# A softplus in one function, three chunks of each layer norm a stage earlier, experts' weights kept in the on-chip memory, and scan rings counted in halves of a step

## What was changed

- Softplus is one ACT function (`ACT.Softplus`) on each half chunk, reading the accumulator; relu, absolute value, exponential, logarithm and the correction are gone. The products `delta * u` are made by DVE for one chunk at a time. The negated `A` and the diagonal of `D` are made near the stage's start.
- Of each layer norm but the first, chunks 0 to 2 are normalised at the end of the stage before (`ahead`), after their last addition; only chunk 3 is left to the stage that reads it.
- The experts' weights are loaded into tensors that live through the whole program, in the queue of other late weights in the first stage, and both expert stages read them. The two indices of the best experts are found by comparisons and a maximum rather than by an index search.
- In the scan, decays and states lie in a ring of three halves of a step (four before), and the products read by PE in one buffer for each half (two before). The carried value is copied for each half. Loops of the scan and expert stages are unrolled.

The diff, cut to its core:

```diff
...
-    def __init__(self, m, g, x, xn, xT, turned, rounds=1, w=None):
+    def __init__(self, m, g, x, xn, xT=None, turned=None, rounds=1, w=None, first=0, last=NC):
         self.g, self.x, self.xn, self.xT, self.turned, self.rounds, self.w = g, x, xn, xT, turned, rounds, w
-        self.bn = m.sb("bn_stats", [P, NT, 6])
-        self.mean_var = m.sb("mean_var", [P, NT, 2])
-        self.var_eps = m.sb("var_eps", [P, NT])
-        self.rstd = m.sb("rstd", [P, NT])
+        self.first, self.last = first, last
+        self.bn, self.mean_var, self.var_eps, self.rstd = g.norm
...
+    def at(self, c, r):
+        return self.rounds * (c - self.first) + r
+    def here(self, c):
+        return self.first <= c < self.last
...
         STEPS = NC + 3
         items = []
-        for s in range(STEPS):
+        for s in range(NC + 1):
             items += [("u", s, h) for h in range(NH2) if s < NC]
-            items += [("dt", s - 3, h) for h in range(NH2) if s >= 3]
-            items += [("xd", s - 2, 0)] if 2 <= s < NC + 2 else []
-            items += [("gate", s - 1, h) for h in range(NH2) if 1 <= s <= NC]
-        late = {"u": 0, "gate": 1, "xd": 2, "dt": 3}
-        reader = {"u": raw_copied, "xd": xd_ready, "dt": relu_done, "gate": gate_ready}
+            items += [("xd", s - 2, 0)] if s >= 2 else []
+            items += [("gate", s - 1, h) for h in range(NH2) if s >= 1]
+        items += [("dt", c, h) for c in range(2) for h in range(NH2)]
+        items += [("xd", NC - 1, 0)]
+        items += [("dt", c, h) for c in range(2, NC) for h in range(NH2)]
+        reader = {"u": raw_copied, "xd": xd_ready, "dt": delta_ready, "gate": gate_ready}
...
+            def softplus(c):
+                for h in range(NH2):
+                    act.wait_ge(made, product_made("dt", c, h))
+                    act.activation(delta[:, h, chunk(c)], bank("dt", c, h), ACT.Softplus,
+                                   bias=w["dt_b"][:, h:h + 1]).then_inc(delta_ready, 1)
             act.wait_ge(w.loaded, w.full)
...
+                if s == NC + 1:
+                    softplus(0)
...
-                if s == NC + 1:
-                    act.wait_ge(abs_done, NC)
-                    act.activation(neg_a[:, :, :], w["a_log"][:, :, :], ACT.Exp).then_inc(a_exp, 1)
-                    act.activation(e[:, :, halves[0]], e[:, :, halves[0]], ACT.Exp, scale=-1.0).then_inc(exp_done, 1)
-            act.wait_ge(abs_done, NH2 * NC)
-            act.activation(e[:, :, halves[1]], e[:, :, halves[1]], ACT.Exp, scale=-1.0).then_inc(exp_done, 1)
-            act.wait_ge(conv, tap(NC - 1, CONV - 2, NH2 - 1))
-            for n, half in enumerate(halves):
-                act.wait_ge(exp_done, n + 1)
-                act.activation(ln[:, :, half], e[:, :, half], ACT.Ln, bias=1.0).then_inc(ln_done, 1)
-        def lost_in_rounding(eng, n):
-            half = halves[n]
-            eng.wait_ge(rounded, n + 1)
-            eng.tensor_tensor(t[:, :, half], e[:, :, half], t[:, :, half], ALU.subtract).then_inc(lost[n], 1)
-            eng.wait_ge(lost[n], 1)
-            eng.wait_ge(relu_done, NC * (n + 1))
-            eng.tensor_tensor(delta[:, :, half], delta[:, :, half], t[:, :, half], ALU.add).then_inc(lost[n], 1)
-        def times_u(eng, n):
-            eng.wait_ge(delta_ready, n + 1)
-            eng.tensor_tensor(du[:, :, halves[n]], delta[:, :, halves[n]], u[:, :, halves[n]], ALU.mult).then_inc(du_ready, 1)
-        def round_sum(dve, n):
-            half = halves[n]
-            dve.wait_ge(exp_done, n + 1)
-            dve.tensor_scalar(t[:, :, half], e[:, :, half], 1.0, 1.0, ALU.add, ALU.subtract).then_inc(rounded, 1)
+            softplus(1)
+            second(NC - 1)
+            softplus(2)
+            softplus(3)
...
+                    dve.wait_ge(a_exp, 1)
+                    link(dve.tensor_scalar(neg_a[:, :, :], neg_a[:, :, :], -1.0, None, ALU.mult))
+                    for h in range(NH2):
+                        link(dve.tensor_scalar(diag_d[:, h, :], g["ident"][:, :], w["d"][:, h:h + 1], None, ALU.mult))
...
-                if s >= 3:
-                    c = s - 3
-                    for h in range(NH2):
-                        dve.wait_ge(abs_done, NH2 * c + h + 1)
-                        dve.tensor_scalar(delta[:, h, chunk(c)], bank("dt", c, h), w["dt_b"][:, h:h + 1], 0.0,
-                                          ALU.add, ALU.max).then_inc(relu_done, 1)
-                if s == NC + 1:
-                    round_sum(dve, 0)
-            dve.wait_ge(a_exp, 1)
-            link(dve.tensor_scalar(neg_a[:, :, :], neg_a[:, :, :], -1.0, None, ALU.mult))
-            for h in range(NH2):
-                link(dve.tensor_scalar(diag_d[:, h, :], g["ident"][:, :], w["d"][:, h:h + 1], None, ALU.mult))
-            round_sum(dve, 1)
-            lost_in_rounding(dve, 1)
-            for n, half in enumerate(halves):
-                dve.wait_ge(ln_done, n + 1)
-                dve.wait_ge(lost[n], 2)
-                dve.tensor_tensor(delta[:, :, half], delta[:, :, half], ln[:, :, half], ALU.add).then_inc(delta_ready, 1)
-            times_u(dve, 1)
+            for c in range(NC):
+                dve.wait_ge(delta_ready, NH2 * (c + 1))
+                dve.tensor_tensor(du[:, :, chunk(c)], delta[:, :, chunk(c)], u[:, :, chunk(c)], ALU.mult).then_inc(du_ready, 1)
...
-        decay = [m.sb(f"decay{s}", [P, NH2, SCT]) for s in range(2)]
-        state = [m.sb(f"state{s}", [P, NH2, SCT]) for s in range(2)]
-        read = [m.sb(f"read{s}", [P, NH2, SCT]) for s in range(2)]
+        decay = [m.sb(f"decay{s}", [P, SCT]) for s in range(3)]
+        state = [m.sb(f"state{s}", [P, SCT]) for s in range(3)]
+        read = [m.sb(f"read{s}", [P, SCT]) for s in range(2)]
...
+        def time(q, first=0, last=SCT):
+            return slice(q // NS * SCT + first, q // NS * SCT + last)
+        def half(q, h):
+            return (NH2 * q + h) % 3
...
+            for q in range(STEPS):
+                if q + 1 < STEPS:
+                    rows(q + 1)
+                if q % NS == 0 and q:
+                    pe.wait_ge(gated, NH2 * (q // NS))
+                    skip(q // NS)
+                sum_states(q)
...
+            def step(q):
                 for h in range(NH2):
-                    dve.wait_ge(b_ready, q * NH2 + (h + 1))
-                    dve.tensor_tensor(drive[:, h, :], du[:, h, k * SCT:(k + 1) * SCT], drive[:, h, :],
-                                      ALU.mult).then_inc(drive_ready, 1)
-                at_least(dve, carried, q, q - 1 if k + 1 < NSC else NS * (NSC - 1))
+                    dve.wait_ge(rows_spread, NH2 * q + h + 1)
+                    dve.tensor_tensor(drive[:, h, :], du[:, h, time(q)], drive[:, h, :], ALU.mult).then_inc(drive_ready, 1)
                 for h in range(NH2):
-                    dve.wait_ge(drive_ready, q * NH2 + (h + 1))
-                    dve.wait_ge(decay_ready, q * NH2 + (h + 1))
-                    at_least(dve, read_ready, q, q * NH2 + (h - 3))
-                    dve.tensor_tensor_scan(state[s][:, h, :], decay[s][:, h, :], drive[:, h, :],
-                                           carry[:, h, ds(n, 1)], ALU.mult, ALU.add).then_inc(scanned, 1)
+                    if NH2 * q + h >= 3:
+                        dve.wait_ge(carried, min(NH2 * q + h - 2, NH2 * NS * (NSC - 1)))
+                    dve.wait_ge(drive_ready, NH2 * q + h + 1)
+                    dve.wait_ge(decay_ready, NH2 * q + h + 1)
+                    if NH2 * q + h >= 3:
+                        dve.wait_ge(read_ready, NH2 * q + h - 2)
+                    dve.tensor_tensor_scan(state[half(q, h)][:, :], decay[half(q, h)][:, :], drive[:, h, :],
+                                           carry[:, h, q % NS:q % NS + 1], ALU.mult, ALU.add).then_inc(scanned, 1)
...
+            for q in range(STEPS):
                 for h in range(NH2):
-                    pool.wait_ge(scanned, q * NH2 + (h + 1))
-                    if h == NH2 - 1 and k + 1 < NSC:
-                        pool.tensor_copy(carry[:, :, ds(n, 1)], state[s][:, :, SCT - 1:SCT]).then_inc(carried, 1)
+                    pool.wait_ge(scanned, NH2 * q + h + 1)
+                    if q // NS + 1 < NSC:
+                        pool.tensor_copy(carry[:, h, q % NS:q % NS + 1], state[half(q, h)][:, SCT - 1:SCT]).then_inc(carried, 1)
                     if h == 0:
-                        pool.wait_ge(c_loaded[s], r * 16 + 16)
-                    at_least(pool, summed, q, q * NH2 + (h - 3))
-                    pool.tensor_tensor(read[s][:, h, :], state[s][:, h, :], c_rows[s][:, :], ALU.mult).then_inc(read_ready, 1)
-            in_pairs(pool, step)
+                        pool.wait_ge(c_loaded[q % 2], 16 * (q // 2 + 1))
+                    if q:
+                        pool.wait_ge(summed, NH2 * (q - 1) + h + 1)
```

(85 more changed lines are left out.)

273 lines of the change are left out of this document (116 added, 157 removed).

## The computation

```python
x = x + mamba_0(_layernorm(x))       # selective scan, 256 channels x 16 states, then a small FFN
x = x + moe(_layernorm(x))           # 8 experts computed densely, top-2 weights from a softmax
x = x + attention_0(_layernorm(x))   # 16 heads of 8, causal; normalises its input a second time
x = x + moe(_layernorm(x))           # the same weights as the first time
x = x + mamba_1(_layernorm(x))
x = x + qlora_mlp(_layernorm(x))     # three inner blocks, each with its own layer norm
x = x + attention_1(_layernorm(x))   # alibi
x = x + qlora_mlp(_layernorm(x))     # the same weights as the first time
```

```python
xz = x @ in_proj_w.T
u, z = jnp.split(xz, 2, axis=-1)
u = jax.nn.silu(causal_dwconv(u, conv_w, conv_b))
x_dbl = u @ x_proj_w.T
dt, Bm, Cm = x_dbl[..., :8], x_dbl[..., 8:24], x_dbl[..., 24:]
delta = jax.nn.softplus(dt @ dt_proj_w.T + dt_proj_b)
A = -jnp.exp(A_log)
# per token: h = exp(delta * A) * h + delta * u * Bm;  y = sum over states of h * Cm
y = selective_scan(u, delta, A, Bm, Cm) + u * D
y = y * jax.nn.silu(z)
```

## Baseline

| | before |
|---|---|
| time, median of 3 runs | 2250.76 us (2249.52 to 2252.89) |
| the profiled execution's own time | 2255.21 us |
| its span in the profile | 2253.4 us |
| PE busy | 1847.1 us (82%) |
| DVE busy | 1723.9 us (77%) |
| ACT busy | 1102.9 us (49%) |
| POOL busy | 463.3 us (21%) |
| bytes moved by DMA | 96.50 MB, 43 GB/s over the span |

### Its profile

The page is one execution under the profiler, slowest core; times in us unless marked ns, Lnnn a source line. Parts: engine busy times, 40 slices in busy tenths (PEclk is TensorE's granted clock), DMA queues, the critical chain, the costliest instruction groups (busy, mean ns, idle before and its releaser), DMA issues. The chain is left out here.

```text
span 2253.4 us, 48041 instructions
## 1 busy us (share of the span) xinstructions
PE 1847.1 (82%) x18116; PEld 897.4 (40%) x18116; DVE 1723.9 (77%) x3657; ACT 1102.9 (49%) x2023; POOL 463.3 (21%) x342
## 2 busy tenths in 40 slices
PE   6377777999479999998699964777685999999957
PEld 2122235344235555554434321222342555555524
DVE  5999975555679999993655469999766899999745
ACT  5433322322328778787222263333152777887825
POOL 2566641000200000000100025766431000000012
PEclk9699998999769999999799987999886999999978
DMA  3121201000111222212100001212003132222110
GB/s 104 42 82 67 82 30 57 1 0 0 56 47 41 51 52 52 46 36 34 58 0 0 0 8 49 84 65 78 25 1 106 26 55 60 52 50 50 30 16 19
DMA packets 43053, 96.50 MB, mean 43 GB/s; under 512 B 14153, under 2 KB 18189, under 8 KB 41438
## 3 DMA queue, kind: packets, MB, share of 16 engines
q1 hardware_dynamic: 41694, 91.04, 15.7%
q10 hardware_dynamic: 1152, 2.64, 0.3%
HBM read 75.42 MB, written 17.04 MB: 41 GB/s over the span
## 5 line engine op out<-in xcount | busy, mean ns | idle before, releaser
L1805 ACT ACTIVATE a1hd_probs<-a1hd_ps_k 128x512 f32<-128x512 f32 (+3 forms) x640 | 302.2, 543 | 118.2 <-PE a1hd_ps_k L1703 79.1
L1805 ACT ACTIVATE a0hd_probs<-a0hd_ps_k 128x512 f32<-128x512 f32 (+3 forms) x640 | 302.3, 543 | 117.0 <-PE a0hd_ps_k L1703 79.8
L1685 PE MATMUL a0hd_ps_q<-a0hd_k_op,a0hd_q_op 72*32 72x512 bf16 (+3 forms) x2560 | 270.5, 368 | 27.9 <-DMA a0hd_k_op<-a_k_parts 18.1
L1685 PE MATMUL a1hd_ps_q<-a1hd_k_op,a1hd_q_op 84*32 84x512 bf16 (+3 forms) x2560 | 270.3, 368 | 27.8 <-DMA a1hd_k_op<-in_alibi_k 18.1
L1763 DVE TENSOR_REDUCE a0hd_maxes<-a0hd_ps_q 128x1 f32<-128x512 f32 x384 | 252.1, 685 | 24.8 <-PE a0hd_ps_q L1685 21.7
L1763 DVE TENSOR_REDUCE a1hd_maxes<-a1hd_ps_q 128x1 f32<-128x512 f32 x384 | 252.2, 685 | 24.6 <-PE a1hd_ps_q L1685 21.2
L1699 PE MATMUL a1hd_ps_k<-a1hd_q_op,a1hd_k_op 87*32 87x512 bf16 (+3 forms) x2560 | 262.5, 352 | 7.4 <-ACT a1hd_probs L1805 4.9
L1699 PE MATMUL a0hd_ps_k<-a0hd_q_op,a0hd_k_op 75*32 75x512 bf16 (+3 forms) x2560 | 262.2, 352 | 6.5 <-ACT a0hd_probs L1805 4.9
L1033 ACT ACTIVATE e_silu<-e_psg,e_me_b 128x512 f32<-128x512 f32 x128 | 87.9, 687 | 256.7 <-PE e_psg L947 256.7
L1146 DVE SCALAR_TENSOR_TENSOR e_mid<-e_psv,e_me_b,e_silu 128x512 f32<-128x512 f32 x128 | 95.8, 750 | 108.6 <-PE e_psv L949 104.8
L608 POOL TENSOR_TENSOR m1sc_read<-m1sc_state,m1sc_c_rows 128x1024 f32<-128x1024 f32 x64 | 150.1, 2356 | 76.8 <-DVE m1sc_state L580 51.5
(11 more groups left out here) (349 smaller groups left out, 3322.7 us busy)
## 6 DMA issues: line engine op xcount, KB each, us to landing
m0sc_c_rows<-m_c_rows SPq DMA_DIRECT2D x32, 512.0 KB, 3.5
m1sc_c_rows<-m_c_rows SPq DMA_DIRECT2D x32, 512.0 KB, 3.6
a_oT<-a_outputs SPq DMA_DIRECT2D x32, 256.0 KB
a0hd_q_op<-a_q_parts SPq DMA_DIRECT2D x16, 288.0 KB
a0hd_k_op<-a_k_parts SPq DMA_DIRECT2D x16, 288.0 KB
a_outputs<-a0hd_o_sb SPq DMA_DIRECT2D x256, 18.0 KB
a1hd_q_op<-a_q_parts SPq DMA_DIRECT2D x16, 288.0 KB
a1hd_k_op<-a_k_parts SPq DMA_DIRECT2D x16, 288.0 KB
```

The lines of the kernel that those rows point to most:

```text
L1685: last = pe.matmul(ps_q[32 * r:32 * r + 32, bank, 0:width], q_op[k % SLOT][0:NR, part(t, r)], k_op[k % SLOT][0:NR, kc * CH:kc * CH + width ...
L1805: act.activation(probs[:, n % PSLOT, 0:width], ps_k[:, n % KB, 0:width], ACT.Exp).then_inc(exp_done, 1)
```

## A guess before measuring

It took the softplus tail over ACT, DVE and POOL to set the end of each mamba's input stage, and DVE the scan's step. 2250.8 - 55 - 14 - 3 = 2179 us, range 2162 to 2202 us.

## Timing with the edit

New time over old: 0.9741, so faster.

The changed kernel takes 2191.76 us (median of 4 runs, 2189.87 to 2195.47) beside 2250.14 us for the kernel before (median of 4, 2248.82 to 2252.89). The ratio is 0.9741 with a 95% interval of 0.9724 to 0.9758: 58 us less. The forecast was 2179 us with a range of 2162 to 2202 us.

A forecast was written before the change was run, and what follows sets the result against it.

The forecast's parts named there:

- 55 us from the softplus: Mamba input stages: one softplus function turns the tail into an ACT chain, saving 55 us in the two mambas.
- 14 from the layer norms: All stages: norms done ahead remove PE's wait at a stage's start, 14 us in all, 8 at the first attention.
- 3 from the rest: Kept weights, the index search and unrolled loops act beside the path; given 3 us.
- The step that was mis-sized: Mamba input stage: last product ends near 60.3 us instead of 88.0, saving 27.5 us in each mamba.
- The 8 us at the first attention: First attention, which normalises twice and waits 13.8 us: norms ahead gain 8 us of the 14 there.
- The other 6 us: Remainder of the 14 us from norms ahead, for all stages other than the first attention.
- The other half of the step: Norm work is not gone: DVE does it at the end of the stage before, with little slack after some stages.
- the danger that was named: Scan: single read buffers make POOL wait for PE, adding 1.3 us to 64 steps, about 2262 us; slower: 0.03.

The follow-up runs named there:

- the kernel with the stand-in: The whole change with the sigmoid written where the softplus stands, against the changed kernel; 2186.95 us, ratio 0.9708 to the kernel before.
- the traces of two kernels: Whole change with sigmoid for softplus: all layer norms in place, 2209.94 us; norms in place in the two MLPs only, 2193.01 us.

## Looking back

### Why the prediction was right, and which of its terms were off

**The whole.** The forecast of 2179 us stood 13 us under the measured 2191.76, inside its range of 2162 to 2202. It was the sum of three terms: 55 us from the softplus, 14 from the layer norms, 3 from the rest. Measured with a stand-in for the softplus, they are 47.2, 23.0 and -6.0 us. All three were off, in both directions, and the errors partly cancelled. That the sum came so near is in part luck. The measured terms add up to the 64.1 us by which the kernel with the stand-in is faster; the change itself gained 58.4, and the 5 us between the two are not explained.

**The main cause.** The gain is made in mamba's input stage. With this stage alone changed (a sigmoid in the softplus's place, which has the same price), the kernel took 2203.94 us instead of 2251.09, 47.2 us less, where the whole change gained 58 us. Before, that stage ended in passes over all tokens on three engines, and its last product ended at 88.0 us in the first mamba; after, it ends at 60.1 us. From the last pair of activations of `u` on, this tail took 36.3 us, and takes 13.2 us in the first mamba and 16.9 in the second with the new input stage alone. The stage was changed as a whole: what the one function has in it, beside the earlier preparation of `A` and `D` and the products by chunk, is not measured apart.

**What in the old tail cost so much.** ACT was through with its last logarithm at 68.0 us, and the last 20 us before 88.0 were passes of DVE and POOL alone. These did not run side by side: a DVE pass of 2.29 us took 6.48 us beside a pass of POOL, and it ended 2.15 us after POOL's. With only the rounding correction left out of the kernel before (four passes of DVE and two of POOL), the time fell by 20.5 us to 2230.81 us, and the tail by 10.7 us in each mamba. With only the preparation of `A` and `D` moved out of the tail, the tail became just 1.0 us shorter in each mamba, as the passes behind them then met POOL instead (the whole fell by 3.5 us, in part by faster scans that the edit does not touch). How much of the 36.3 us is the stretching, and how much the passes' own time, is not separated. The Trainium skill ("SBUF — State Buffer", section "SBUF: two separate sides") says that POOL shares a pair of ports under an exclusive lock with DVE instructions that have two SBUF inputs (while POOL reads SBUF) or use a two-port mode: the one that comes second stands still until the first has finished. By that rule the trace agrees: a DVE pass with two SBUF inputs that started at 64.95 us beside a POOL pass ending at 69.28 us was done at 71.43 us.

**The step that was mis-sized: 27.5 us in each mamba.** The forecast had the last pair of activations of `u` start at 49.2 us in the first mamba and the last product end at 60.3, 27.5 us before the old 88.0 (27.7 by its own figures). The end was measured at 60.1, but by two errors that cancelled: the chain began at 46.6 us rather than 49.2, and had a wait for PE of 2.4 us in it that was not forecast. And not all of the 27.9 us between 88.0 and 60.1 was the change's. The traced execution of the kernel before came to that pair at 51.70 us, and one with the same instructions up to there (only the rounding correction was left out, further on) at 48.62. The start of the scan moved by 1.2 us less than the last product, as SyncE's last transfer now ends the stage. The second mamba was taken to be the same and is not. The new input stage alone gave 25.3 us in the first mamba's block and 21.7 in the second's, 47.2 us by the medians instead of 55. The timeline of ACT in the second mamba of the changed kernel shows its waits for PE in the tail:

```profile
1304.04 0.59 ACT L340 ACTIVATE m1in_xd<-m1in_acc 40x512 f32<-40x512 f32 x1 [3.33 <-PE m1in_acc L297]
...
1309.46 0.69 ACT L314 ACTIVATE m_delta<-m1in_acc,all_m_dt_b 128x512 f32<-128x512 f32 x1 [1.02 <-PE m1in_acc L302]
1311.17 0.69 ACT L314 ACTIVATE m_delta<-m1in_acc,all_m_dt_b 128x512 f32<-128x512 f32 x1 [1.02 <-PE m1in_acc L302]
```

Table loads explain little of the difference. The experts' stage ahead of it had left ACT with the table for silu, so the kernel before needed no load until the tail. The exponential of `A`, moved to the start, brings one in and the silu then needs another, 2.6 us together. But the first lies in a wait for PE, and with the new input stage alone ACT's copy of the third chunk's norm starts 18.35 us after the block before, instead of 17.93, so 0.4 us are left of the two. The first mamba had two such loads in both kernels. What weighs more is PE's clock, which was at half: the granted clock in the changed kernel, by stretch (busy us of PE, PEld, DVE, ACT, POOL, then the clock):

```profile
1295.00:1300.00 5.00, 5.00 (x11) 1.64 (x9) 0.15 (x1) 4.79 (x8) 2.29 (x2) 0.86 0.14 33
1300.00:1305.00 5.00, 5.00 (x7) 1.13 (x7) 1.23 (x1) 1.64 (x4) 0.00 (x0) 0.50 0.08 20
1305.00:1313.00 8.00, 6.13 (x8) 1.95 (x6) 3.66 (x3) 4.71 (x8) 2.59 (x2) 0.50 0.09 21
```

The last eight products for softplus took 7.19 us here and 4.27 us in the first mamba. ACT waited 3.33 us and twice 1.02 us for PE, 3.0 us more than the 2.39 us in the first mamba, where the tail (from the last pair of activations of `u` on) took 13.5 us; here it took 16.6. The Trainium skill ("ScalarE activation tables: per-element evaluation and per-set limits", section "What a function is on this engine") says that with the same operands every function costs the same and that two functions in different sets are one table load of 1283 ns apart. The trace agrees on both: a pair of softplus takes 1.27 us, a pair of absolute values took 1.26, and each load 1.28.

**The step that was undersized: 14 us from the norms.** With all norms put back in place the kernel took 2209.94 us instead of 2186.95, so they are worth 23.0 us. The 8 us at the first attention were right (8.2 by the traces). The other 6 us, for all other stages together, were too few: they came to about 15. With the norms of the two MLPs alone put back in place, the kernel took 2193.01 us, so these alone bring 6.1 us. The experts' blocks are 2.5 and 2.2 us shorter with all norms ahead. The forecast counted the waits of PE at the stages' heads less the moved work, and left out what a stage's head does to PE's clock. With the norms in place the last MLP ran with a granted clock of 0.65, 0.50 and 0.65 in three stretches of 10 us, and with the norms ahead with 0.73, 0.83 and 1.00. In this MLP the wait became shorter and the matmuls faster at once, and the block went from 63.5 to 55.1 us. PE's busy time fell from 49.1 to 46.6 us in it, so the clock can account for about 2.5 of the 8.4 us, and for about 4 of the 14.8 us in both MLPs. So it is a part of what was missing, and not the larger one; how the rest divides over the stages is not shown by runs of their own. The other half of the step, that the work is not gone but comes back in the stage before, was right: with the norms of the two MLPs put back, the MLPs grew by 14.8 us and the two blocks ahead of them shrank by 8.5 us. The wait of PE for these norms grew by 16.7 us (from 5.8 to 22.5), so the gain behind the barrier was no more than the wait removed.

**The step that had no ground: 3 us from the rest.** Kept weights, unrolled loops, the index search and the rings bring nothing in sum: the kernel with them and the new input stage, but without the norms ahead, took 2209.94 us, the one with the new input stage alone 2203.94. The intervals of the two ratios to the kernel before (0.979 to 0.9825 and 0.9765 to 0.9798) overlap by little, so a cost is likelier than the gain of 3 us. What the kept weights do is not separated from the loops.

**What held as forecast.** The scan is unmoved. Its step stays at 6.74 us, no scan waits, and the danger that was named, POOL held up by PE through the single read buffer, exists (37 us of POOL's waiting in the first scan) but never reaches DVE. The first scan stage is 2 us longer and the second 2 us shorter than before. In both kernels eight matmuls in the middle of each scan take either 5.4 or 6.7 us (3.7 in both scans of one other run), and the shorter time fell on the first mamba before and on the second after; the last eight of a scan vary alike, by 1 us.

### What to carry to other kernels

Before pricing passes that are divided between DVE and POOL, look whether their durations are those of the passes alone: where two SBUF-to-SBUF passes overlap in a timeline and one has twice its usual length or more, add up their lone durations as if they ran one after the other. Taking away a small pass can gain almost nothing there, as the next one then meets the other engine. Do not copy a stage's gain from its first occurrence to its second without looking at the granted clock of PE in both. Nor take the trace of one execution for the stage's length: the same instructions were 3 us apart in two. Work moved ahead of a barrier shortens a wait and can raise the next stage's clock, but it must be paid for in the stage that does it: here 14.8 us gained and 8.5 us paid at the two MLPs, and by the traces of two kernels 3.8 gained and 5.6 paid at the last attention. So both blocks have to be measured.

### What the runs showed of the hardware

- Two instructions of DVE on small operands, 128x32 and 128x128, took 3.38 and 4.59 us beside passes of POOL of 4.5 us, and 0.17 and 0.29 us when POOL was not in their way: a small instruction waits for POOL's pass as a large one does.
- The granted clock of PE was 0.86 from 1295 to 1300 us and 0.50 from 1300 to 1305 us, and PE was counted busy without a gap in both (5.00 of 5.00 us). What PE ran there were, but for the first microsecond, matmuls with 40 output partitions and with 8 rows of input.
- The same eight matmuls in the middle of the two scans of one program took 5.40 and 6.67 us before, 6.74 and 5.40 us after; around the short ones the granted clock was 0.72, around the long ones 0.53 and 0.51. In the kernel before with the preparation of `A` and `D` moved, they took 3.70 us in both scans, with a granted clock of 1.00. A difference of 1 to 3 us between two such stages says nothing about a change.
